# Expert stages: routing done a quarter of the tokens at a time, in one block with the slot work, and small loads counted apart from the weights

## What was changed

The two blocks become one. The routing's counting and placing is done for one quarter at a time, in buffers a quarter as large, and each quarter's positions release GpSimd's scatter of it. Small loads have a semaphore of their own (`s_loaded`), the weights theirs (`w_loaded`); the weights are scaled by ScalarE between the token copies. TensorE routes all four quarters before its slot work. The softmax weights are computed after the last quarter is placed. The slot and gather code is the same. Cut to its core:

```diff
+        S_LOADS, W_LOADS = 1 + GS + 3, 2
         @block.sync
         def _(sp):
+            sp.dma_start(gate_w[:, :], dram["gate_w_t"]).then_inc(s_loaded, 16)
...
+            sp.dma_start(w1[:, :], dram["w1_t"]).then_inc(w_loaded, 16)
+            sp.dma_start(w2[:, :], dram["w2_t"]).then_inc(w_loaded, 16)
+            sp.wait_ge(b_ready, 1)
+            for part in range(3):
+                sp.dma_start(b1[part:part + 1, :], bpart[:, part, 0:BC1]).then_inc(b_moved, 16)
+                sp.dma_start(b2[part:part + 1, :], bpart[:, part, BC1:]).then_inc(b_moved, 16)
+            sp.wait_ge(expert_row, 1)
+            sp.dma_start(tile_expert[:, :], texpT[:, 0:ST]).then_inc(expert_moved, 16)
             for q in range(NQ):
                 sp.wait_ge(scattered[q], 16 * IPG * TG)
...
             pool.wait_ge(core.slots_zeroed, 16 * SLOT_CHUNKS)
             for q in range(NQ):
+                pool.wait_ge(xr_ready, TG * (q + 1))
+                pool.wait_ge(pos_ready, q + 1)
                 scatter_quarter(q)
...
         @block.tensor
         def _(pe):
+            pe.wait_ge(w_ready, 1)
...
+            def ranks(q):
+                pe.wait_ge(member_ready, q + 1)
+                pe.matmul(bank[4 + 2 * (q % 2)], upper[:, :], member[:, 1, :], start=True, stop=True)
+                pe.matmul(bank[5 + 2 * (q % 2)], ones[:, :], member[:, 1, :], start=True, stop=True
+                          ).then_inc(rank_psum, 1)
+            route_tokens_T(0, 0)
+            route_tokens_T(1, 1)
+            for g in range(NTG):
+                gate(g, g % 2)
+                if g + 2 < NTG:
+                    route_tokens_T(g + 2, g % 2)
+                if g % TG == TG - 1:
+                    ranks(g // TG)
+            pe.wait_ge(route_ready, 1)
+            pe.transpose(bank[4][0:NQ, 0:P], texp[:, :], core.ident[:, :]).then_inc(expert_psum, 1)
...
+            pe.wait_ge(w_scaled, 2)
+            pe.wait_ge(b_moved, 16 * 6)
+            pe.wait_ge(expert_row, 1)
+            pe.wait_ge(expert_moved, 16)
             load_experts(0, 0)
             tokens_T(0, 0)
...
         @block.scalar
         def _(act):
+            for g in range(NTG):
+                act.wait_ge(xT_psum, g + 1)
+                act.activation(xT[:, g % 2, :], bank[g % 2], ACT.Copy).then_inc(xT_ready, 1)
+                if g == TG:
+                    act.wait_ge(s_loaded, 16 * S_LOADS)
+                    act.wait_ge(w_loaded, 16 * W_LOADS)
+                    act.activation(w1[:, :], w1[:, :], ACT.Copy, scale=nscale[:, :]).then_inc(w_scaled, 1)
+                if g == 2 * TG:
+                    act.activation(w2[:, :], w2[:, :], ACT.Copy, scale=1.0 / ALPHA).then_inc(w_scaled, 1)
...
         @block.vector
         def _(dve):
...
+            scale(0)
+            scale(1)
...
+            dve.wait_ge(s_loaded, 16 * S_LOADS)
+            dve.tensor_copy(upper[:, :], upper_f)
+            dve.tensor_scalar(gate_w[:, :], gate_w[:, :], nscale[:, :], None, ALU.mult).then_inc(w_ready, 1)
+            dve.wait_ge(b_loaded, 48)
...
+            def place_quarter(q):
...
+                if q == 0:
+                    dve.wait_ge(b_moved, 16 * 6)
...
+                dve.tensor_tensor(member[:, 1, :], member[:, 1, :], member[:, 0, :], ALU.add).then_inc(member_ready, 1)
+                if q + 1 < NQ:
+                    for g in range(TG * (q + 1) + 2, TG * (q + 2)):
+                        scale(g)
+                dve.wait_ge(rank_psum, q + 1)
...
+                for k in range(TOPK):
+                    c.link(dve.tensor_tensor(prod, chosen[:, k, :], flat_et(place), ALU.mult))
+                    c.link(dve.tensor_reduce(index[:, :, k], by_e(prod), AXX, ALU.add))
+                dve.tensor_copy(pos[:, q * TQ:(q + 1) * TQ, :], index[:, :, :]).then_inc(pos_ready, 1)
...
+            for q in range(NQ):
+                for g in range(TG * q, TG * (q + 1)):
+                    if q == 0 or g + 2 >= TG * (q + 1):
+                        if g + 2 < NTG and g + 2 < TG * (q + 1) + 2:
+                            scale(g + 2)
+                    choose(g, g % 2)
+                place_quarter(q)
+            dve.sem_inc(route_ready, 1)
```

More of the change, by code:

```diff
@@ L1225, in moe_stage @@
         tile_expert = sb("tile_expert", [1, NQ * ST], I32)
-        w_loaded, b_loaded = sem("w_loaded"), sem("b_loaded")
-        w_ready, b_ready, b_moved = sem("w_ready"), sem("b_ready"), sem("b_moved")
+        value = sb("top_value", [P, NT, TOPK])
+        total = sb("exp_total", [P, NT])
+        texp = sb("tile_expert_col", [P, NQ])
+        texpT = sb("tile_expert_rows", [NQ, P], I32)
+        upper = sb("before_matrix", [P, P], BF16)
+        ones = sb("ones_matrix", [P, P], BF16)
+        xs = sb("slot_x", [P, 2, GS, D])
@@ new lines, in moe_stage @@
+        xsT = sb("slot_x_T", [P, 2, GS * P])
+        lin, act_glu = sb("lin", [P, GS, FF]), sb("act_glu", [P, 2, GS, FF])
+        hw = sb("hidden", [P, 2, GS, FF])
+        hwT = sb("hidden_T", [P, GS * P])
+        y = sb("slot_y", [P, 2, GS, D])
+        fence = sb("fence", [P, 1])
+        QE = TQ * E
+        with ExitStack() as c2:
+            sb2 = lambda name, shape, dtype=F32: sb(name, shape, dtype, c2)
+            chosen = sb2("chosen", [P, TOPK, QE], BF16)
+            member = sb2("member", [P, 2, QE], BF16)
+            count, upto = sb2("count", [P, E, TQ]), sb2("upto", [P, E, TQ])
+            place = sb2("place", [P, TQ, E])
+            xT = sb2("x_rms_T", [P, 2, GS * P])
+            rs, nm = sb2("rms_scale", [P, NT]), sb2("rms_shift", [P, NT])
+            tmp, tmp2, r1 = sb2("tmp", [P, NT]), sb2("tmp2", [P, NT]), sb2("ln_scale", [P, NT])
+            logits = sb2("logits", [P, 2, GS, E])
+            top = sb2("top8", [P, GS, 8])
+            topi = sb2("top8_index", [P, GS, 8], U32)
+            index = sb2("top_index", [P, TQ, TOPK])
+            within = sb2("within_expert", [P, E, TQ])
+            within_q = sb2("within_quarter", [P, E])
+            tiles, cum, le = sb2("slot_tiles", [P, E]), sb2("slot_tiles_upto", [P, E]), sb2("slot_le", [P, E])
+            partition_no = sb2("partition_no", [P, 1])
+            lin_half = sb2("lin_half", [P, 1])
@@ new lines, in moe_stage @@
+        got = sb("gathered", [P, 2, GS, TOPK, D])
+        acc = sb("combined", [P, GS, D])
+        bn_raw = sb("bn_raw", [P, GS, 6])
+        bn_new = sb("bn_new", [P, GS, 2])
+        BC1, BC2 = E * 2 * FF // P, E * D // P
+        BC = BC1 + BC2
+        spare_f = count[:, :, :].rearrange("p e t -> p (e t)")
+        spare_b = member[:, :, :].rearrange("p a n -> p (a n)")
+        upper_f, braw, brest = spare_f[:, 0:P], spare_f[:, P:P + BC], spare_f[:, P + BC:P + 2 * BC]
+        bpart = spare_b[:, 0:3 * BC].rearrange("p (a n) -> p a n", a=3)
@@ L1229, in moe_stage @@
+        s_loaded, w_loaded, b_loaded = sem("s_loaded"), sem("w_loaded"), sem("b_loaded")
+        w_ready, w_scaled, b_ready, b_moved = sem("w_ready"), sem("w_scaled"), sem("b_ready"), sem("b_moved")
         dve_done, sqrt_ready, scales_ready = sem("dve_done"), sem("sqrt_ready"), sem("scales_ready")
@@ L1477, in moe_stage @@
-        xs = sb("slot_x", [P, 2, GS, D])
-        xsT = sb("slot_x_T", [P, 2, GS * P])
-        lin, act_glu = sb("lin", [P, GS, FF]), sb("act_glu", [P, 2, GS, FF])
-        hw = sb("hidden", [P, 2, GS, FF])
-        hwT = sb("hidden_T", [P, GS * P])
-        y = sb("slot_y", [P, 2, GS, D])
-        got = sb("gathered", [P, 2, GS, TOPK, D])
-        acc = sb("combined", [P, GS, D])
-        bn_raw = sb("bn_raw", [P, GS, 6])
-        bn_new = sb("bn_new", [P, GS, 2])
-        fence = sb("fence2", [P, 1])
+        pos_ready, expert_row, expert_moved = sem("pos_ready"), sem("expert_row"), sem("expert_moved")
@@ L1502, in moe_stage @@
         block = ctx.enter_context(nc.Block())
+        S_LOADS, W_LOADS = 1 + GS + 3, 2
         @block.sync
         def _(sp):
+            sp.dma_start(gate_w[:, :], dram["gate_w_t"]).then_inc(s_loaded, 16)
+            for t in range(GS):
+                sp.dma_start(gate_b[:, t, :], row(dram["gate_b"]).broadcast_to([P, E])).then_inc(s_loaded, 16)
+            sp.dma_start(nscale[:, :], column(dram["norm_scale"])).then_inc(s_loaded, 16)
+            sp.dma_start(upper_f, dram["before"]).then_inc(s_loaded, 16)
+            sp.dma_start(partition_no[:, :], dram["partition_no"]).then_inc(s_loaded, 16)
+            sp.dma_start(lin_half[:, :], dram["lin_half"]).then_inc(b_loaded, 16)
+            sp.dma_start(braw[:, 0:BC1], dram["b1_split"].rearrange("(p n) -> p n", p=P)).then_inc(b_loaded, 16)
+            sp.dma_start(braw[:, BC1:], dram["b2_flat"].rearrange("(p n) -> p n", p=P)).then_inc(b_loaded, 16)
+            sp.dma_start(w1[:, :], dram["w1_t"]).then_inc(w_loaded, 16)
[6 more added lines that the diff above has]
+            sp.dma_start(tile_expert[:, :], texpT[:, 0:ST]).then_inc(expert_moved, 16)
             for q in range(NQ):
@@ L1543, in _, with route_tokens_T, gate @@
```

(122 more changed lines are left out.)

217 lines of the change are left out of this document (removed).

## The program it belongs to

```python
def _L1_ffn_ref(x, norm_scale, gate_w, gate_b, w1, b1, w2, b2):   # E=32, K=4, H=F=128
    t = _rmsnorm(x, norm_scale)
    g = t @ gate_w.T + gate_b
    tf, gf = t.reshape(-1, H), g.reshape(-1, E)
    vals, idx = jax.lax.top_k(gf, K)
    w = jax.nn.softmax(vals, axis=-1)
    combine = jnp.zeros((T, E)).at[jnp.arange(T)[:, None], idx].add(w)
    h1 = jnp.einsum('th,efh->tef', tf, w1) + b1
    hw = _swiglu(h1) * combine[:, :, None]
    out = jnp.einsum('tef,ehf->th', hw, w2) + combine @ b2
    return x + out.reshape(B, S, H)

x = x + 0.5 * _L1_ffn_ref(_layernorm(x, axis=-1), ...)   # moe_a
x = x + _L1_attn_ref(_layernorm(x, axis=-1), ...)        # retention
x = x + 0.5 * _L1_ffn_ref(_layernorm(x, axis=-1), ...)   # moe_b
```

## The kernel as it stood

| | us |
|---|---|
| time, median of 3 (lowest, highest) | 3382.89 (3373.38, 3389.38) |
| the profiled execution's own time | 3374.45 |
| its span | 3372.7 |
| PE busy | 2160.5 (64%) |
| DVE (VectorE) busy | 1996.5 (59%) |
| ACT (ScalarE) busy | 1112.9 (33%) |
| POOL (GpSimd) busy | 1423.2 (42%) |
| 256 scatters of the second expert stage (L1520), busy | 249.2 |
| 256 gathers of the second expert stage (L1531), busy | 248.1 |

### One profiled run, no edit

The page is one execution under the profiler, slowest core; times in us unless marked ns, Lnnn a source line. Parts: engine busy times, 40 slices in busy tenths (PEclk is TensorE's granted clock), DMA queues, the critical chain, the costliest instruction groups (busy, mean ns, idle before and its releaser), DMA issues. The chain is left out here.

```text
span 3372.7 us, 55038 instructions
## 1 busy us (share of the span) xinstructions
PE 2160.5 (64%) x14050; PEld 1475.8 (44%) x14053; DVE 1996.5 (59%) x5725; ACT 1112.9 (33%) x2153; POOL 1423.2 (42%) x1431
## 2 busy tenths in 40 slices
PE   3283677777778618440899993068884119999900
PEld 1262344444444317430788882023334118888800
DVE  7764788787888676390223564368896703336642
ACT  2121565565566412120344441011111104444400
POOL 0011222222222001006777777646660177777774
PEclk9696899999999859755899996579995559999955
DMA  3800322232222000101556552100001025555522
GB/s 82 279 0 6 76 71 65 65 70 58 70 65 71 18 1 0 78 0 46 149 167 168 169 165 85 48 4 0 0 0 78 8 68 167 167 166 168 158 62 83
DMA packets 336801, 269.86 MB, mean 80 GB/s; under 512 B 42380, under 2 KB 310354, under 8 KB 336210
## 3 DMA queue, kind: packets, MB, share of 16 engines
q1 hardware_dynamic: 202578, 151.46, 16.1%
q0 software_dynamic: 32768, 67.17, 6.3%
q10 hardware_dynamic: 101376, 50.34, 6.2%
HBM read 141.22 MB, written 125.83 MB: 79 GB/s over the span
## 5 line engine op out<-in xcount | busy, mean ns | idle before, releaser
L1137 DVE TENSOR_REDUCE att_maxima<-all_psum 128x2 f32<-128x512 f32 x512 | 346.9, 685 | 136.5 <-PE all_psum L794 118.1
L1520 POOL DMA_INDIRECT slots_x<-moe_b_x_scaled,moe_b_pos x256 | 249.2, 973 | 230.1 <-POOLq L1239 152.3
L1520 POOL DMA_INDIRECT slots_x<-moe_a_x_scaled,moe_a_pos x256 | 249.3, 974 | 218.0 <-POOLq L1239 140.2
L923 ACT ACTIVATE att_exps<-all_psum 128x512 f32<-128x512 f32 x512 | 288.9, 585 | 56.7 <-PE all_psum L783 56.5
L1531 POOL DMA_INDIRECT moe_b_gathered<-slots_y,moe_b_pos x256 | 248.1, 969 | 83.9 <-issue 80.6
L1531 POOL DMA_INDIRECT moe_a_gathered<-slots_y,moe_a_pos x256 | 248.0, 969 | 83.9 <-issue 80.7
L1688 DVE TENSOR_SCALAR moe_b_lin<-all_psum 128x512 f32<-128x512 f32 x96 | 66.4, 692 | 328.5 <-ACT moe_b_act_glu L1641 328.1
L1688 DVE TENSOR_SCALAR moe_a_lin<-all_psum 128x512 f32<-128x512 f32 x96 | 66.4, 692 | 328.4 <-ACT moe_a_act_glu L1641 328.0
L783 PE MATMUL all_psum<-att_q_stack,att_k_stack 128*128 128x256 bf16 x1024 | 195.3, 279 | 73.4 <-ACT att_exps L923 41.0
L794 PE MATMUL all_psum<-att_k_stack,att_q_stack 128*128 128x256 bf16 x1024 | 201.9, 280 | 40.5 <-DVE att_maxima L1137 24.5
L1571 PE MATMUL all_psum<-moe_a_w,moe_a_slot_x_T 128*128 x768 | 185.1, 385 | 0.0
(11 more groups left out here) (499 smaller groups left out, 5244.1 us busy)
## 6 DMA issues: line engine op xcount, KB each, us to landing
slots_x<-zeros SPq DMA_DIRECT2D x48, 512.0 KB, 7.0
moe_a_slot_x<-slots_x SPq DMA_DIRECT2D x96, 256.0 KB
slots_y<-moe_a_slot_y ACTq DMA_DIRECT2D x96, 256.0 KB
moe_b_slot_x<-slots_x SPq DMA_DIRECT2D x96, 256.0 KB
slots_y<-moe_b_slot_y ACTq DMA_DIRECT2D x96, 256.0 KB
att_k_stack<-att_parts SPq DMA_DIRECT2D x192, 96.0 KB
att_parts<-att_qk_parts SPq DMA_DIRECT2D x64, 192.0 KB
att_q_stack<-att_parts SPq DMA_DIRECT2D x128, 64.0 KB
```

What stands on the lines that cost most here:

```text
L923: act.activation(probs[:, c % RING, :], bank[B_ATT[c % 2]], ACT.Exp, scale=float(1.0 / np.sqrt(DH))).then_inc(exp_ready, 1)
L1137: dve.tensor_reduce(maxima[:, qt, CH * pair:CH * (pair + 1)], bank[B_MAX[c % 2]].rearrange("p (h k) -> p h k", h=CH), AXX, ALU.max).then_i ...
L1520: pool.indirect_dma_start(out=slots_x, out_offset=bass.IndirectOffsetOnAxis(ap=pos[:, t, k:k + 1], axis=0), in_=xs_all[:, t, :], in_offset ...
```

## A guess before measuring

It took each expert stage as a row of hardly overlapping phases, with slot work waiting for routing and the first scattered quarter. Starting slot work 89 us earlier in two stages gives 3382.9 less 178, 3205 us, range 3180 to 3240.

## Measured

Change in run time: -5.0%.

| | before | after |
|---|---|---|
| time, median (lowest, highest), us | 3381.53 (3373.38, 3389.38) | 3213.16 (3209.0, 3217.27) |
| span of the profiled execution, us | 3372.7 | 3210.5 |
| DVE busy, us | 1996.5 | 2024.0 |
| POOL busy, us | 1423.2 | 1433.7 |
| granted TensorE clock, mean | 0.835 | 0.851 |

The ratio is 0.9502, 95% interval [0.9484, 0.9520]: 168 us (162 to 174) less. No engine's busy time fell by more than 1.2 us (ScalarE's, 1112.9 to 1111.7; TensorE's rose from 2160.5 to 2162.5); the gain is idle time. In the profiled executions it is 162.2 us of span.

The account below looks back on a forecast made before the run.

Parts of the forecast that it names:

- another path: Each expert stage: TensorE's first slot transpose waits for the first scattered quarter, then 426 us of slot work and a 163 us tail.
- the risk that the forecast priced: Scatters beside busy VectorE lastingly slow to 2.0 us each, 128 us a quarter; stages scatter-bound, about 3405 us; slower had 0.03.
- The load wait: Start of routing: most of VectorE's 21.97 us wait for expert weights goes, about 19 us in the second stage.
- The bias rows: First quarter's routing: moving these loads behind the weights stalls it by about 4 us.
- The first quarter's positions: Second stage: a quarter of routing costs about 27 us by VectorE's work; positions of quarter 0 are ready near 2589.
- The added small instructions: VectorE's routing by quarters: some 80 more small instructions add 8 to 10 us over the four quarters.
- A quarter was priced at 82 us: GpSimd's scatters: 256 take 326 us, 1.27 each, so 82 us a quarter; quarter 0 scattered by 2672.
- a milder risk: VectorE's routing and the first quarter's scatter stretch by a tenth or two, costing 10 to 20 us a stage.
- Slot work and tail only shift: Second stage: TensorE's 426 us and the 163 us tail shift by 89 us, slot work starting near 2680, not 2769.
- the two paths arrive together: Before slot work: whole routing ends near 2675, quarter 0 is scattered by 2672, so nothing further is gained there.
- twice 89: Both expert stages, built alike, each gain 89 us: 178 us in all, from 3382.9 to 3205 us.

## Afterwards

### Why the prediction was right

The change shortened the kernel from 3381.5 to 3213.2 us; 3205 had been forecast, with 3180 to 3240 as the range; the gain was 168 us where 178 had been summed.

Times written +t below are us from VectorE's first instruction of an expert stage, of the second stage where nothing is said.

**The main cause.** In an expert stage GpSimd's queue runs from the first known positions to the last gather: 256 scatters, then the gathers, in the kernel before without a pause over 2.1 us. Before, it began when all tokens were routed, at +136.7; now a quarter of the tokens suffices and it begins at +47.1. With the scatters alone held back until all positions were known, the changed kernel took 3369.25 us: 152 of the 168 us were gone.

The forecast had reasoned by another path: TensorE's 426 us of slot work, which start when the first quarter is scattered, and a tail of 163 us. Both paths start with the first positions, so the shift comes out the same by either. For the risk that the forecast priced it does not. If a scatter had taken 2.0 us, it said, the kernel would have come to 3405 us; but GpSimd gathers only after its last scatter. As an estimate from the trace of the kernel before, 512 us of scatters from 2589 on and 331 us of gathers would have ended near 3432 us and not at 3341.8, 90 us later in each stage, at some 3560 us in all.

**The load wait.** The forecast took off 19 of the 21.97 us in which VectorE waited for expert weights that routing doesn't use. The wait did fall to 3.23 us in the second stage, but it had become shorter by 18.7 only because other work was put into it; the first work behind the wait, the scaling of the gate weights, came 14.6 us earlier in the first stage and 15.6 in the second. Putting the wait for the weights back into the changed kernel cost 27 us over both stages, and taking it out of the kernel before, alone, saved 28. The bias rows, forecast to stall the first quarter by about 4 us, stalled it by 2.44 (1.53 in the first stage). Issued behind 6 MB of weights still under way, they took 13.8 to 14.9 us to land; with the wait for the weights put back ahead of them, 2.4 to 3.8. The Trainium skill, "DMA: Bandwidth & Descriptors", section "Queues, rings and completion order", says that what SyncE issues goes over one ring on each DMA engine, whose descriptors are taken in ring order; by that rule the rows queue behind the weights. The trace agrees so far: the rows landed at 2492.0 to 2496.2, the two weight loads at 2486.8 and 2495.0. That the transfers only shared the DMA engines' time is not ruled out by it.

**The first quarter's positions.** Forecast at 2589 - 2547.2 = +41.8; they came at +45.8 (2510.8 in a stage that starts at 2465.0). This is the term that was sized too small. The forecast left 3.0 us of load wait and 4 of stall in the 41.8, so 34.8 for all else; measured, these two were 3.23 and 2.44, and all else took 40.1. The second stage up to the positions of each quarter (length, then busy time and count of PE, PEld, DVE, ACT and POOL, granted clock, DMA share, GB/s):

```profile
2465.00:2510.80 45.80, 18.92 (x82) 16.71 (x82) 35.44 (x148) 13.43 (x12) 0.00 (x0) 0.50 0.38 144
2510.80:2538.70 27.90, 11.61 (x50) 10.21 (x50) 26.39 (x113) 5.78 (x5) 20.77 (x20) 0.50 0.14 45
2538.70:2566.70 28.00, 11.61 (x50) 10.21 (x50) 26.49 (x113) 3.67 (x5) 21.60 (x22) 0.50 0.15 50
2566.70:2591.60 24.90, 4.80 (x18) 3.70 (x18) 22.29 (x96) 0.00 (x0) 19.41 (x19) 0.50 0.15 48
```

VectorE (DVE) is busy for 35.44 us in the first quarter and for 22.29 to 26.49 in the others. The first one scales eight groups of tokens, in 8.7 us, though only four of them are its own: the code runs ahead of itself by four, and half of the 8.7 us belongs to the second quarter. Whether the positions would come that much earlier without it was not tried.

The added small instructions had been estimated at 8 to 10 us over four quarters, and that held: up to the last positions of the second stage VectorE was busy for 101.9 us before and for 110.5 in the changed kernel with both gains undone (scatters held, weights waited for). There the last positions came 6.0 us later than before and the first scatter only 3.7, as it follows them by 1.1 us where, with the end of a block between, it had followed by 3.4.

**The scatters.** A quarter was priced at 82 us. Beside the busy VectorE the first took 87.6 (2512.1 to the slot load issued at 2599.66). From the first scatter to the 64th it was 84.9 us, and 79.8 with the scatters held until VectorE was done. The forecast had named it as a milder risk, routing and first scatters stretched by a tenth or two at 10 to 20 us a stage; it came true at some 5 us: 332.6 us from the first scatter to the last, against 327.0 with the scatters held and 326.0 before. The start of the slot work it delayed by less, for the forecast had 91 us from the positions to it, and 91.8 were measured. The Trainium skill, "SBUF — State Buffer", section "A bandwidth-pool intuition that's wrong (but worth ruling out)", warns of more: software-generated DMA descriptors wait while VectorE holds the port pair that it shares with GpSimd, and one such DMA grows from about 620 ns to about 3100. Here 27 of the first 64 scatters took over 1000 ns, where one did before, the longest of all 256 took 1466, and the median stayed at 958; that VectorE's port use is what stretched them is argued from that page, and no run separated it from other causes.

**Slot work and tail only shift.** Nearly. TensorE's first slot transpose came at +137.6 (forecast 2680 - 2547.2 = +132.8), 84 us earlier than before, while the positions of the last quarter were there at 2591.6, a few microseconds ahead of the end of the first quarter's scatters: the two paths arrive together, as forecast. But in the second stage the last gather had gained 80.0 us and not the 84.1 of the first. There VectorE waited 6.01 us for the first gathered rows, where it had waited 1.55 before the change:

```profile
2868.95 1.14 DVE L1683 TENSOR_SCALAR moe_b_combined<-x_resident,moe_b_keep_scale,moe_b_keep_shift 128x128 f32 x4 [6.01 <-DMA moe_b_gathered<-slots_y,moe_b_pos]
```

TensorE went through its slots in the meantime, then stood for 4.54 us, and its next eight slot matmuls took 3.51 us, where such a group takes 1.89 at full clock. Its timeline:

```profile
2867.34 1.16 PE L1437 MATMUL all_psum<-moe_b_w,moe_b_hidden_T 128*128 x8
2873.03 1.11 PE L1425 MATMUL all_psum<-ident,moe_b_hidden 128*128 128x128 f32 x4 [4.54 <-DVE moe_b_hidden L1670]
2873.94 1.06 PE L1400 MATMUL all_psum<-ident,moe_b_slot_x 128*128 128x128 f32 x4
2874.79 3.51 PE L1415 MATMUL all_psum<-moe_b_w,moe_b_slot_x_T 128*128 x8
```

GpSimd, in its turn, waited for VectorE to free the buffers of the gathers (us in all, times, longest):

```profile
POOL moe_b_gathered L1341 <- DVE moe_b_fence L1696: 9.7, 5, 2.8
POOL moe_a_gathered L1341 <- DVE moe_a_fence L1696: 3.2, 3, 1.8
```

In the first stage VectorE's wait stayed at 1.63 us, and nothing was lost.

So the step that missed, by about 5 us of 89 a stage, is the price of the first quarter: its positions came 4.0 us late, which is 5.3 more for its work and 1.6 less for the stall, and the slot work 4.8 us late. Two stages of 84.1 and 80.0 us stand where twice 89 had been summed; of the 4 us more that the second one lost, 1 lies in its scatters, and 3 in its gathers (334.9 us from the last scatter to the last gather, where it had been 331.9), behind the wait for the first gathered rows, which the forecast had not looked at. None of this is large beside the 168 us; that they would come from an earlier first scatter was foreseen.

### What to carry to other kernels

Where one engine's long queue of work (here 512 indirect DMAs on GpSimd) starts only when a whole phase on another engine has ended, cut the phase so that the first part of its results releases the queue; the gain is how much earlier the queue starts, and the cost of working in parts is read from a run in which the queue is held back (10 us here). Look at which loads a wait counts: one semaphore for small and large ones makes the small ones cost what the large ones take. Look into the first part for work that belongs to the later ones: it stands ahead of all that the part releases (here about 4 us of scaling for the second quarter). And price work that will newly run side by side a few per cent up (6% on the first quarter's scatters here), on the very stretch that gates the rest.

### What the runs showed of the hardware that was not expected

Where TensorE reached the first gathered rows sooner, the slots as a whole took longer. When slot work begins, TensorE is at half clock (granted 0.5, 1.2 GHz). In the kernel before the second group of slot matmuls still took 3.39 us, and in the changed one, second stage, 1.89: the clock rose a group earlier. That brought TensorE about 2.7 us sooner to the 57th group (VectorE's last slot instruction ahead of the wait started 259.6 us after the first slot transpose, instead of 262.3), but the gathered rows came 1.8 us later by the same count. VectorE's wait grew from 1.55 to 6.0 us, TensorE stood for 4.5, and came back at half clock, 3.51 us for eight matmuls of 1.89. The granted clock around it (third number from the end, behind the busy times of PE, PEld, DVE, ACT and POOL) in the changed kernel, second stage:

```profile
2858.00:2866.00 8.00, 8.00 (x61) 7.05 (x59) 2.00 (x3) 3.34 (x7) 6.17 (x7) 1.00 0.55 157
2866.00:2874.00 8.00, 3.46 (x24) 2.77 (x23) 4.73 (x14) 2.34 (x5) 5.96 (x7) 0.83 0.52 148
2874.00:2882.00 8.00, 8.00 (x43) 6.62 (x42) 5.01 (x22) 2.05 (x4) 6.07 (x7) 0.75 0.29 85
```

Over the twelve expert stages of the six traces, the time from first to last slot transpose was 426.5 to 426.8 us where that wait was 1.55 to 1.70 us (four stages), 427.6 with 2.70, 428.2 to 428.9 with 3.93 to 3.97 (three) and 430.2 to 431.1 with 6.00 to 6.03 (four). A few microseconds of wait on VectorE thus went with up to 4.5 us more at the end of the slots. In seven of the twelve stages the second group of slot matmuls already took 1.89 us, and in just these seven TensorE later stood for 2.4 to 4.5 us and came back with a group of eight at 3.20 to 3.61 us. A stand of 2.4 us was enough for that in three stages. Why the clock rose earlier in some stages than in others these traces do not tell, and no run was made for it.
